# Graph network, second layer: transposes ahead of the one-hots, the final sum one turn later, 16 slots for destination rows

## The edit

VectorE's turn i of the second layer was: OH of i, OHT of i + 2, transposes of i, sum of i - 1. It becomes: transposes of i, OH of i, OHT of i + 2, sum of i - 2. The transposes wait for a new semaphore that TensorE raises after the first four matmuls of z (those that read H1T) and no longer for all of z. The destination rows get 16 slots instead of 13, in memory won by laying ZR, MSGT, M2 and SRCT over tiles of the first layer. In the first layer 32 of their gathers are issued (20 before), in even spacing, and in the second the other 132 are spread over 46 turns instead of four a turn over 36 turns. Of the loads of the second layer's first turns only the window and h1 of turn 0 are issued within the first layer; those of turns 1 and 2, and x1 of turns 0 and 1, follow its last store.

```diff
-            Y_SLOTS, E_SLOTS, D_SLOTS = 3, 3, 13
+            Y_SLOTS, E_SLOTS, D_SLOTS = 3, 3, 16
...
-            SRCT = fsb("SRCT", [P, WINDOW])
-            MSGT = fsb("MSGT", [P, WINDOW])
-            M2 = fsb("M2", [P, WINDOW])
-            ZR = fsb("ZR", [P, 2, SUPER])
+            ZR = H[:, :, :, :].rearrange("p q j d -> p q (j d)")
+            MSGT, M2 = [HE[:, q, :, :].rearrange("p c d -> p (c d)") for q in range(2)]
+            SRCT = RT[:, 0:WINDOW]
...
-                    u, what = divmod(i - LOAD_FROM, 6)
-                    if 0 <= u < 3 and what == 0:
-                        load_window(u)
-                    if 0 <= u < 3 and what == 2:
-                        load_h1(u)
-                    if 0 <= u < 2 and what == 4:
-                        load_x1t(u)
+                    if i == LOAD_FROM:
+                        load_window(0)
+                    if i == LOAD_FROM + 4:
+                        load_h1(0)
+                for t in range(1, 3):
+                    load_window(t)
+                    load_h1(t)
+                    load_x1t(t - 1)
...
+            INSIDE = 4 * (D_SLOTS - 8)
...
-                    k = (t - DST_FROM) // 2
-                    if (t - DST_FROM) % 2 == 0 and 0 <= k < 4 * (D_SLOTS - 8):
+                    k = (t - DST_FROM) * INSIDE // (NB - DST_FROM)
+                    if t >= DST_FROM and k < (t + 1 - DST_FROM) * INSIDE // (NB - DST_FROM):
...
+                k, left = 4 * D_SLOTS, 4 * (NB - D_SLOTS)
                 for t in range(NB - E_SLOTS):
                     pool.wait_ge(src_made, t + 1)
                     fetch_src(t + E_SLOTS)
-                    if t + D_SLOTS < NB:
-                        pool.wait_ge(sel_made, t + 1)
-                        for c in range(4):
-                            fetch_dst(t + D_SLOTS, c)
+                    upto = 4 * D_SLOTS - (-left * (t + 1) // (NB - E_SLOTS))
+                    while k < upto:
+                        if k % 4 == 0:
+                            pool.wait_ge(sel_made, k // 4 - D_SLOTS + 1)
+                        fetch_dst(k // 4, k % 4)
+                        k += 1
...
                 def turn_h1(t):
                     dve.wait_ge(yd_in[t % Y_SLOTS], 16 * (t // Y_SLOTS + 1))
                     if t >= 2:
-                        dve.wait_ge(z2_made, t - 1)
+                        dve.wait_ge(w2a_made, t - 1)
...
-                for i in range(-2, NB + 1):
+                for i in range(-2, NB + 2):
                     if 0 <= i < NB:
+                        turn_h1(i)
                         onehot_2(i)
                     if i + 2 < NB:
                         onehot_t(i + 2)
-                    if 0 <= i < NB:
-                        turn_h1(i)
-                    if 0 <= i - 1:
-                        finish(i - 1)
+                    if 0 <= i - 2:
+                        finish(i - 2)
...
-                            nc.tensor.matmul(z[:, at], w2[0], H1T[:, t % 2, at], start=True, stop=False,
-                                             skip_group_check=True)
+                            last = nc.tensor.matmul(z[:, at], w2[0], H1T[:, t % 2, at], start=True, stop=False,
+                                                    skip_group_check=True)
+                        last.then_inc(w2a_made, 1)
```

## What the kernel has to compute

```python
h = relu(layernorm(x))
x = x + ((1 + eps) * h + segment_sum(h[src], dst)) @ W + b            # layer 0
h = relu(layernorm(x))
m = relu(concat([h[dst], h[src], edge_attr, u[0]]) @ W1.T + b1)       # per edge
agg = segment_sum(m, dst)
x = x + relu(concat([h, agg, u[0]]) @ W2.T + b2)                      # layer 1
```

## Where the time went without the edit

| | value |
|---|---|
| median time | 1013.1 us |
| profiled execution: time, span | 1008.5 us, 1006.6 us |
| second layer, from about | 430 us |
| PE busy over the span; in 500 to 600 us | 88%; 93.03 of 100 us |
| DVE busy over the span; in 500 to 600 us | 87%; 90.37 of 100 us |
| POOL busy over the span; in 500 to 600 us | 69%; 76.52 of 100 us |
| DMA engines' busy share, 200 to 400, 430 to 460, 500 to 600 us | 0.94, 0.43, 0.76 |
| VectorE in one turn: transposes, OH, OHT, sum | 7.17, 1.62, 0.42, 1.23 us |

### Profiler output for the unedited kernel

The page is one execution under the profiler, slowest core; times in us unless marked ns, Lnnn a source line. Parts: engine busy times, 40 slices in busy tenths (PEclk is TensorE's granted clock), DMA queues, the critical chain, the costliest instruction groups (busy, mean ns, idle before and its releaser), DMA issues.

```text
span 1006.6 us, 16840 instructions
## 1 busy us (share of the span) xinstructions
PE 888.6 (88%) x4469; PEld 610.8 (61%) x4469; DVE 879.6 (87%) x2437; ACT 586.9 (58%) x1328; POOL 690.9 (69%) x743
## 2 busy tenths in 40 slices
PE   0599999999999899939999999998999999998997
PEld 0366666666666666626666666665666666665664
DVE  3799999999999999638898888888889988989886
ACT  0499999999999999924333333333333333333332
POOL 2777777777777667777777777777777777774500
PEclk9999999999999999959999999999999999999999
DMA  4569999999999899645777777777777777786652
GB/s 115 137 196 246 253 243 261 253 247 256 268 261 272 249 260 296 189 131 147 228 240 236 207 217 217 252 223 218 221 235 240 208 218 225 245 222 199 204 175 105
DMA packets 259744, 221.81 MB, mean 220 GB/s; under 512 B 66220, under 2 KB 229488, under 8 KB 259648
## 3 DMA queue, kind: packets, MB, share of 16 engines
q1 hardware_dynamic: 236464, 175.10, 58.7%
q0 software_dynamic: 22144, 45.40, 17.3%
q10 hardware_dynamic: 1040, 0.22, 0.1%
HBM read 143.56 MB, written 77.07 MB: 219 GB/s over the span
## 4 chain that ended last, share of the span: by engine, by line
DVE 23%; POOL 22%; ACT 15%; PE 14%; issue 12%; SPq 7%; DMA 6%; POOLq 0%; ACTq 0%; DVEq 0%
POOL YG L448 11%; POOL YS L441 9%; DVE H1T L597 8%; DVE ST L489 7%; ACT H L636 6%; ACT H L624 5%; PE pw L792 3%; DMA DB<-in_dst_dram 3%; PE ps L770 3%; DVE OH L538 3%; PE ps L765 3%; DVE HE L528 2%; ACT X1T L663 2%; SPq L109 2%; POOL XG L458 1%
## 5 line engine op out<-in xcount | busy, mean ns | idle before, releaser
L597 DVE STREAM_TRANSPOSE H1T<-YD 32x256 f32<-32x256 f32 x784 | 341.5, 436 | 10.1
L458 POOL DMA_INDIRECT XG<-in_x_dram,pair_windows x245 | 239.7, 978 | 105.6 <-issue 78.7
L448 POOL DMA_INDIRECT YG<-h_scratch,pair_windows x245 | 239.7, 978 | 94.5 <-issue 72.5
L441 POOL DMA_INDIRECT YS<-h_scratch,pair_windows x196 | 194.3, 992 | 56.7 <-issue 56.1
L673 ACT ACTIVATE ZR<-ps,c_cols 128x1024 f32<-128x1024 f32 x49 | 54.6, 1114 | 213.1 <-PE ps L775 213.1
L624 ACT ACTIVATE H<-XD,NMR,RX 128x128 f32<-128x128 f32 x392 | 163.7, 517 | 2.9 <-DVE NMR L518 2.9
L636 ACT ACTIVATE H<-pw,NMR,RX 128x128 f32<-128x128 f32 x392 | 142.4, 470 | 3.7 <-DVE NMR L518 1.7
L719 PE MATMUL ps<-OH,HE 128*128 128x368 f32 (+1 forms) x392 | 125.3, 463 | 0.0
L770 PE MATMUL ps<-OH,M 128*128 128x368 f32 (+1 forms) x392 | 124.0, 459 | 0.0
L765 PE MATMUL ps<-H1T,consts_sb 128*128 128x512 f32 x196 | 95.9, 612 | 31.2 <-DVE H1T L597 31.0
L732 PE MATMUL ps<-RT,w0s 128*128 128x512 f32 x196 | 98.4, 620 | 23.3 <-ACT RT L646 21.8
(11 more groups left out here) (91 smaller groups left out, 1499.7 us busy)
## 6 DMA issues: line engine op xcount, KB each, us to landing
XD<-in_x_dram SPq DMA_DIRECT2D x49, 512.0 KB
x1t_scratch<-X1T SPq DMA_DIRECT2D x49, 512.0 KB, 7.2
h_scratch<-H SPq DMA_DIRECT2D x49, 512.0 KB
YD<-h_scratch SPq DMA_DIRECT2D x49, 512.0 KB, 5.7
XR<-x1t_scratch SPq DMA_DIRECT2D x49, 512.0 KB
out_dram<-XR SPq DMA_DIRECT2D x49, 512.0 KB, 6.4
EA<-in_eaT_dram SPq DMA_DIRECT2D x98, 160.0 KB, 3.4
XG<-in_x_dram,pair_windows POOLq DMA_INDIRECT x245
```

Source lines behind the costliest of these rows:

```text
L441: nc.gpsimd.indirect_dma_start(out=YS[:, t % D_SLOTS, c, :], out_offset=None, in_=h1_dram[0:min(t + 2, NB) * SUPER, :], in_offset=bass.Ind ...
L448: nc.gpsimd.indirect_dma_start(out=YG[:, t % E_SLOTS, c, :], out_offset=None, in_=h1_dram, in_offset=bass.IndirectOffsetOnAxis(ap=PW[:, t, ...
L458: nc.gpsimd.indirect_dma_start(out=XG[:, t % G_SLOTS, c, :], out_offset=None, in_=x, in_offset=bass.IndirectOffsetOnAxis(ap=PW[:, t, c, 0: ...
L597: last = nc.vector.transpose(h1t[f:f + BLOCK, :, n:n + BLOCK], h1[n:n + BLOCK, :, f:f + BLOCK])
```

## A guess before measuring

After the change, gap-free TensorE was to bound the second layer at 10.65 to 10.7 us a turn. Gain 0.7 us x 47 turns = 33 us, loss 3 us between layers: 1013.1 - 33 + 3 = 983 us, range 973 to 1000.

## Timing with the edit

Faster: a run takes 4.5% less time than it did.

After the change the kernel takes 967.03 us (median of 4 runs, 966.10 to 967.47), against 1012.75 us in the same comparison: ratio 0.9546, 95% interval 0.9518 to 0.9573, so 45.7 us or 4.5% less. The forecast of 983 us had the direction right and the gain too small, and its range of 973 to 1000 us does not hold the result.

What follows compares the result with a forecast made beforehand.

Steps and rivals of the forecast that it cites:

- both limits had to go: Second layer: nine GpSimd fetches need 11.3 to 11.5 us a turn; VectorE's 2.00 us DB wait keeps later turns as long.
- the wait for DB no longer holds TensorE up when the transposes go first: Second layer: DB's wait falls beside VectorE's slack, with 10.4 us of work a turn; TensorE's 1.56 us H1T wait is lifted.
- The length of the new turn: Second layer: TensorE alone is left, 10.55 us without a gap, taken as 10.65 to 10.7 us per turn.
- The length of the old turn: Second layer before the change: 44 turns fill 500 us (176 matmuls, four to a turn), so 11.36 us a turn.
- The passage between the layers: Between the layers: loads of turns 1 and 2 (about 2.8 MB) meet the last store and first gathers, 3 us lost.
- the first layer: First layer: same engines, twelve more fetches in GpSimd's idle time, so nothing gained or lost.
- The way to the other side: Second layer: late sum delays SyncE's next window, loop 8.6 us; landing of 7.5 us gives 11.6 us turns, 1026 us; slower 0.05.

## Afterwards

### Why the prediction had the direction right and the size wrong

**The main cause.** In the second layer two limits stood at nearly the same height, and the change lifts both; then TensorE sets the turn, at 10.38 us. VectorE waited some 2 us for DB (the `dst` values of a window) ahead of 7.17 us of transposes of h1 that TensorE needed, which made turns of 11.3 us, and GpSimd had nine gathers of 1.28 us in a turn, 11.5 us. With VectorE's new order alone the kernel took 1004.34 us, 9.3 us less than before; with the 16 slots and the spread gathers alone 1008.69 us, 4.9 us less; with these two and nothing else 967.08 us, and with the whole change, which also moves the first turns' loads, 967.03 us, 45.7 us less. The two together bring three times the sum of the two alone. In VectorE's part it is the place of the transposes that counts: with the final sum put back in its old place the kernel took 967.15 us, with the transposes waiting for all of z again 964.57 us. Whether the three more slots or the even spread do more in GpSimd's part is open: no run has one without the other.

**That both limits had to go: right.** The prediction read it from the trace of before: nine gathers make 11.3 to 11.5 us, and turns without destination gathers were no shorter because of the wait for DB. (Its 88.2 us of idle time over 226 gathers would be 0.39 us each; the 0.30 us that it used is the 67.1 us of issue among them, the rest is a wait for TensorE.) The chain of work that ended last names both limits before the change, and lifting one leaves the other, between 460 and 850 us: with VectorE's new order alone TensorE waits 28.0 us for the source rows YG, with the gathers spread alone 25.0 us for the transposed H1T. The Trainium skill, page "Perfetto Trace Analysis", section "DMA Instruction — SWDGE (GPSIMD)", says that the profiled end of such a gather is the end of writing its descriptors and not of the transfer. The traces agree: before the change the fifth gather of turn 0 ended at 442.39 us (441.45 and 0.94), and TensorE began on its rows, having waited for them, at 444.04 us. So the 11.5 us of nine gathers is time of GpSimd's issuing, not of the transfers. From 500 to 900 us GpSimd was busy for only 76% of the time; the rest were gaps of 0.3 us between two gathers, and the DMA engines were busy for 75 to 76%.

**That the wait for DB no longer holds TensorE up when the transposes go first: right.** Between 460 and 850 us VectorE's waits for DB fall from 32.4 us to 8.8 us, and TensorE has no wait in that stretch. They need not fall for that: with VectorE's new order alone they were 35.1 us, and TensorE had no wait for H1T either. The Trainium skill, page "DMA: Bandwidth & Descriptors", section "Rules for kernel authors", advises to issue a DMA early, compute, and wait on its semaphore late. This case agrees, with a number for what the wait's place alone can cost: before the change DB took 4.5 us from its issue to its use (646.89 to 651.37 us), and VectorE's wait of up to 2.2 us became a wait of TensorE of up to 1.9 us where 7.17 us of needed work stood behind it; with that work ahead of it TensorE felt nothing.

**The length of the new turn: the step that failed.** The prediction took 10.65 to 10.7 us, measured was 10.38 us: TensorE's whole work of a turn without any gap. It had 10.55 us from one start of the matmuls that read H1T to the next, less a printed idle time, and added 0.10 to 0.15 us without a row for it. No wait remained, and the subtraction was poor: in the trace of before every second turn already ran without a gap, as the starts of L765, the matmuls that read H1T, show:

```profile
613.69 1.98 PE L765 MATMUL ps<-H1T,consts_sb 128*128 128x512 f32 x4 [1.87 <-DVE H1T L597]
...
624.11 1.94 PE L765 MATMUL ps<-H1T,consts_sb 128*128 128x512 f32 x4
...
636.39 1.98 PE L765 MATMUL ps<-H1T,consts_sb 128*128 128x512 f32 x4 [1.74 <-DVE H1T L597]
```

From 613.69 to 624.11 us it is 10.42 us, and from there to 636.39 us, with the wait for H1T in it, 12.28 us. So it goes through most of the layer; VectorE, too, waits for DB only 17 times in the 390 us from 460 to 850 us, and why it is every second turn no run settles. Two starts of the same instruction give a turn directly, and the shortest such distance comes within 0.05 us of what is left once the waits are gone. This mis-sizing is 0.3 us times 48 turns, 14 us of the gain.

**The length of the old turn: too long.** It was taken as 11.36 us, from 176 matmuls in 500 us; from the first to the last start of L765 (456.11 to 995.74 us) 48 turns take 11.24 us each. This made the gain 6 us too large, and by luck hid a part of the first error. By the traces the second layer's turns give 48 x (11.24 - 10.37) = 41.8 us, where the prediction had 33 us.

**The passage between the layers: the direction right, the size not, and the other half missed.** 3 us of loss were estimated, from no row, for the loads that meet there. The passage got 4.5 us longer (15.5 against 11.1 us), for the most part because the first gathered rows landed 5.6 us after the profiled end of their gather and not 1.7 us. But the first layer, where the prediction saw nothing to gain, ended 2.8 us earlier without those loads than before, and 4.3 us earlier than with them put back. With the early loads all back the kernel took 967.08 us against 967.03 us, so on balance they are worth nothing.

**The rest.** The two profiled executions differ by 40.9 us in span, the medians by 45.7 us, as the profiled execution of before, 1008.5 us, lay 4 us under its median. So of the 15.6 us that the forecast gain of 30.1 us fell short, the traces explain 10.8: 8.8 in the turns and 2 around them; the other 4.8 come of that fast execution of the kernel before. Its runs lie between 1006.98 and 1023.38 us in all comparisons, those of after between 966.10 and 967.47 us. A likely reading is that turns which hang on when a load lands vary with it, and turns of TensorE alone do not. The runs fit it (with the gathers spread alone, the wait for DB still in place, ten lie between 1006.61 and 1013.65 us), but none tests it.

**The way to the other side: not here, but real.** The prediction named the loop from the late sum through SyncE, the window and its landing back to the sum, priced at 8.6 us plus what landing may grow, which stays below the turn. In the kernel after it does: TensorE never waits for it. With the transposes put back behind the one-hots and the sum left late, it became the limit: 16.43 us a round and 1241.88 us. There the transposes stand inside the loop and no longer beside it; 8.6 and 7.2 us make 15.8 of the 16.43 us. Landing did not grow: the second DB took 3.8 us from its issue to its use.

### What to carry to other kernels

When a turn has two limits of nearly the same length, each fix alone looks worthless (0.9% and 0.4% here) and both together bring 4.5%; read the chain over the whole steady stretch, count which lines share it, and judge such fixes as a pair. An engine that is 76% busy can be one of the limits: look at what its gaps wait for. Take the turn that will be left from the distance between two starts of the same instruction in turns without a wait, and add nothing where the next limit has slack. Putting work off by a turn is harmless only as long as no queue that issues in order waits for it ahead of a load that is needed soon after: here the same delay cost nothing with the transposes first, and some 233 us with them behind the one-hots (1241.88 against 1008.69 us, two kernels that differ besides only in the semaphore and the early loads, each worth nothing in the kernel after).

### What the runs showed of the hardware that was not expected

- TensorE's granted clock. In the kernel with the transposes put back and the sum left late it was idle 2.3 to 5.2 us in one piece in each turn from 600 to 800 us, and the mean granted clock was 0.85 to 0.86 of the upper level, 2.4 GHz, so it fell to the lower one, 1.2 GHz, for a part of each stretch. With VectorE's order alone the clock was 0.98 to 1.00 over stretches of 100 us, but not in every turn: it was 0.76 from 603 to 610 us, where a wait of 1.98 us for YG ended at 605.41 us, and the five transposes of YG took 1.32 us where after a wait of 0.95 us they took 0.77 us. In the passage between the layers it was 0.61 after the change and 0.62 before, with TensorE busy about half of the 30 us.
- A single gather by GpSimd now and then takes 1.33 to 2.02 us busy instead of 0.94 us, before the change and after it (eight of 312 from 500 to 900 us before). Over the 400 us from 500 us on the kernel before shows 312 gathers, 1.28 us for each with its issue and not the 1.25 us of two that follow each other undisturbed; for nine a turn that is 0.3 us more. With VectorE's order alone it was 1.31 us each over 252 gathers, and the turns that hung on them took 11.78 us.
